# A layer norm scaled on ScalarE, one expert-bias product per phase, and fewer first dummies in a two-layer GNN and MoE kernel

### What is the reference?

```python
x = x + _L0_gnn_ref(_layernorm(x), adj, ...)      # relu(((1+eps) x + adj @ x) @ W1 + b1) @ W2 + b2
x = x + _L0_ffn_ref(_layernorm(x), ...)           # 8 experts, 128 -> 256 -> 128, gelu, sum of the top 2
x = x + _L1_gnn_ref(_layernorm(x), adj, ...)      # graph convolutions over 5 small groups of tokens, fused
x = x + _L1_ffn_ref(_layernorm(x), ...)           # tokens + 8 experts, 128 -> 128 -> 128, weights of the top 2
# an expert of layer 1:  out = out + combine[:, e:e+1] * (gelu(tokens @ w1[e] + b1[e]) @ w2[e] + b2[e])
```

### What does the change do?

- The last normalisation of layer 1 (`norm3`) is applied by ScalarE, as x times rstd plus a shift; VectorE computes the shift, -mean times rstd.
- `weighed` is counted by block, and a weighing waits for the one of its own block two instructions before it rather than for the whole unit; statistics are counted by block too. The bias unit, over both blocks, waits for both.
- Both blocks' routing rows of a phase are turned in one transposition (64 rows) and enter one bias product, 64 x 128 by 64 x 256, against a table with the biases of block 0 and block 1 in separate columns. In layer 1 this product is float32r with high and low parts (`rows_part`, three more VectorE instructions per phase; `split_b2_late` once). The table is a DMA of its own, issued early.
- `WARM` goes from 36 to 14, the other dummies from 24 to 34, and all tables of places are new.

```diff
-WARM = 36
+WARM = 14
 PE_PLACES = [
-    ("idle", 4, -1), ("agg0", 0, -1), ("idle", 6, -1), ("hid0", 0, -1), ("agg0", 1, -1), ("x1", 0, -1),
-    ("agg0", 2, -1), ("agg0", 3, -1), ("idle", 10, -1), ("hid0", 1, -1), ("idle", 2, -1), ("xt", 0, -1),
-    ("idle", 2, -1), ("x1", 1, -1), ("score", 0, 2), ("hid0", 2, 2), ("rows", 0, 11), ("x1", 2, 13), ("hid0", 3, 19),
+    ("idle", 7, -1), ("agg0", 0, -1), ("idle", 5, -1), ("hid0", 0, -1), ("idle", 3, -1), ("x1", 0, -1),
+    ("idle", 13, -1), ("agg0", 1, -1), ("idle", 1, -1), ("agg0", 2, -1), ("xt", 0, -1), ("idle", 5, -1),
+    ("agg0", 3, -1), ("score", 0, -1), ("hid0", 1, 2), ("x1", 1, 7), ("rows", 0, 12), ("xt", 1, 28), ("score", 1, 32),
...
 DVE_PLACES = [
-    ("stats0", 0, -1), ("norm0", 0, -1), ("eps", 0, -1), ("stats0", 1, -1), ("stats0", 2, -1), ("norm0", 1, -1),
-    ("stats0", 3, -1), ("norm0", 2, -1), ("norm0", 3, -1), ("x1", 0, -1), ("stats1", 0, -1), ("gate_w", 0, -1),
-    ("split", 0, -1), ("norm1", 0, -1), ("split", 1, -1), ("xt", 0, -1), ("x1", 1, -1), ("stats1", 1, -1),
+    ("stats0", 0, -1), ("eps", 0, -1), ("norm0", 0, -1), ("stats0", 1, -1), ("norm0", 1, -1), ("stats0", 2, -1),
+    ("gate_w", 0, -1), ("x1", 0, -1), ("norm0", 2, -1), ("stats1", 0, -1), ("stats0", 3, -1), ("norm1", 0, -1),
+    ("norm0", 3, -1), ("xt", 0, -1), ("split", 0, -1), ("split", 1, -1), ("b2", 0, -1), ("gate", 0, -1),
...
             load_w1(0)
+            sp.dma_start(biases[:, :], a["biases"]).then_inc(s["biases_loaded"], 16)
             load_adj(2)
...
+            def norm3(m):
+                act.wait_ge(s["shift_done"], m + 1)
+                for b in range(2):
+                    g = 2 * m + b
+                    last = nc.scalar.activation(normed[3][:, g, :], phase_x(GROUPS + m)[:, b, :], ACT.Identity,
+                                                bias=shift[:, g:g + 1], scale=rstd[3][:, g:g + 1])
+                last.then_inc(ln[3]["normed"], 1)
...
-                if not new:
-                    dve.wait_ge(s["weighed"], u)
...
                 for b in range(2):
                     g = 2 * (p % GROUPS) + b
+                    if not new:
+                        dve.wait_ge(s["weighed"], 2 * u - 1 + b)
...
-                last.then_inc(s["weighed"], 1)
+                    last.then_inc(s["weighed"], 1)
...
                 V.tensor_tensor(rows1[:, to, 0:E], picked[:, to, :], wide(per_total[:, to], 2, E), ALU.mult)\
-                    .then_inc(s["rows_done"], 1)
+                    .then_inc(s["weights_done"], 1)
+                dve.wait_ge(s["weights_done"], m + 1)
+                V.tensor_copy(rows_part[:, to, 0:E], rows1[:, to, 0:E])
+                V.tensor_copy(rows_part[:, to, 2 * E:3 * E], rows1[:, to, 0:E]).then_inc(s["rows_hi_done"], 1)
+                dve.wait_ge(s["rows_hi_done"], m + 1)
+                V.tensor_tensor(rows_part[:, to, E:2 * E], rows1[:, to, 0:E], rows_part[:, to, 0:E].bitcast(F32),
+                                ALU.subtract).then_inc(s["rows_done"], 1)
...
-                for b in range(2):
-                    at = slice((p % GROUPS) * W + b * P, (p % GROUPS) * W + (b + 1) * P)
-                    if p < GROUPS:
-                        last = mm(y_at(u)[:, b * P:(b + 1) * P], rows_t0[:, at], e0_b2[0:ROWS, :],
-                                  start=True, stop=True)
-                    else:
-                        last = mm(y_at(u)[:, b * P:(b + 1) * P], rows_t1[:, at], e_b2[0:ROWS, 1, :],
-                                  start=True, stop=True)
+                rows_t, e_b2_ = (rows_t0, e0_b2) if p < GROUPS else (rows_t1, e1_b2)
+                last = mm(y_at(u), rows_t[:, p % GROUPS, :], e_b2_[:, :], start=True, stop=True)
                 last.then_inc(s["y_done"], 1)
```

More of the change, by code:

```diff
@@ L77 @@
 SMALL = {"g0_b2": (P,), "gate_w": (2, E), "gate_b": (E,), "rank": (E,), "e0_b1": (C0,)}
-MIDDLE = {"e_b2": (2, P), "part_rows": (PARTS,), "fuse_w": (5,), "slot_group": (5,), "slot_token": (2, P)}
+BIASES = {"e_b2": (2, W), "part_rows": (2,)}
+MIDDLE = {"fuse_w": (5,), "slot_group": (5,), "slot_token": (2, P)}
 LATE = {"g1_w1": (5, 2, P), "g1_w2": (5, 2, P), "g1_b1": (2, S), "g1_b2": (P,), "e1_b1": (C1,)}
 PE_PLACES = [
[4 rows of a table removed]
[L88 to L92, removed]
[5 rows of a table added]
+    ("hid1", 1, 84), ("xt", 3, 84), ("score", 3, 89), ("supp_t", 0, 90), ("supp", 0, 94), ("rows", 3, 94),
+    ("xt", 4, 97), ("conv", 0, 97), ("score", 4, 98), ("fuse", 0, 103), ("rows", 4, 106), ("xt", 5, 116),
+    ("score", 5, 122), ("rows", 5, 131), ("xt", 6, 143), ("score", 6, 147), ("rows", 6, 154), ("xt", 7, 157),
+    ("score", 7, 163), ("rows", 7, 169),
@@ L93 @@
 ]
 ACT_PLACES = [
[L95 to L99, removed]
@@ L100 @@
-    ("rows", 4, 49), ("conv", 0, 49), ("xt", 5, 57), ("rows", 5, 66), ("xt", 6, 68), ("rows", 6, 81), ("xt", 7, 83),
-    ("rows", 7, 91),
+    ("ident", 0, -1), ("agg0", 0, -1), ("gate_w", 0, -1), ("hid0", 0, -1), ("split", 0, -1), ("split", 1, -1),
+    ("xt", 0, -1), ("agg0", 1, -1), ("agg0", 2, -1), ("agg0", 3, -1), ("hid0", 1, 1), ("split", 2, 3),
+    ("split", 3, 5), ("rows", 0, 6), ("xt", 1, 13), ("hid0", 2, 19), ("split", 4, 20), ("rows", 1, 24),
[4 rows of a table added]
+    ("rows", 7, 93),
 ]
 DVE_PLACES = [
[11 rows of a table removed]
[11 rows of a table added]
@@ L115 @@
 ]
 POOL_PLACES = [
[3 rows of a table removed]
-    ("rstd3", 1, 0), ("rstd3", 2, 0), ("tokens", 0, 0), ("tokens", 1, 0), ("tokens", 2, 0), ("route", 1, 0),
-    ("rstd3", 3, 0), ("route", 2, 0), ("route", 3, 0), ("tokens", 3, 0),
[4 rows of a table added]
+    ("route", 2, 0), ("tokens", 2, 0), ("tokens", 3, 0), ("route", 3, 0),
 ]
@@ L174, in program @@
         late_in = sb("late_in", [P, sum(size(shape) for shape in LATE.values())])
-        v = {**views(tiny, TINY), **views(small, SMALL), **views(middle, MIDDLE), **views(late_in, LATE)}
+        biases = sb("biases", [2 * ROWS, sum(size(shape) for shape in BIASES.values())])
+        v = {**views(tiny, TINY), **views(biases, BIASES), **views(small, SMALL), **views(middle, MIDDLE), **views(late_in, LATE)}
         g0_b1, g0_b2 = v["g0_b1"], v["g0_b2"]
@@ L196, in program @@
         e1_w2 = sb("e1_w2", [P, C1 * P])
[L197 to L201, removed]
+        b2_part = sb("b2_part", [2 * ROWS, 2, W], BF16)
+        b2_rest = sb("b2_rest", [2 * ROWS, W])
+        e0_b2 = sb("e0_b2", [2 * ROWS, W], BF16)
+        e1_b2_hi = sb("e1_b2_hi", [2 * ROWS, W], F32R)
+        e1_b2 = sb("e1_b2", [2 * ROWS, W], F32R)
         fuse = sb("fuse", [P, 2, P])
@@ L227, in program @@
         xt_lo = sb("xt_lo", [P, PHASES, W], F32R)
+        shift = sb("shift", [P, B])
         score_b = sb("score_b", [P, 2 * PHASES, E])
@@ L245, in program @@
         rows1 = sb("rows1", [P, B, ROWS])
-        rows_t0 = sb("rows_t0", [ROWS, B * P], BF16)
-        rows_t1 = sb("rows_t1", [ROWS, B * P])
+        rows_part = sb("rows_part", [P, B, ROWS], F32R)
+        rows_t0 = sb("rows_t0", [2 * ROWS, GROUPS, P], BF16)
+        rows_t1 = sb("rows_t1", [2 * ROWS, GROUPS, P], F32R)
         hid = sb("hid", [P, H_RING, W])
@@ L283, in program @@
             warm_set pool_consts consts_set ident_done g0_w1_loaded g0_w2_loaded gate_w_hi gate_w_lo eps_done own_done w1_hi_done w1_lo_done
-            b2_step e0_b2_done fuse_step fuse_d fuse_pow fuse_done
+            b2_step e0_b2_done biases_loaded e1_b2_hi_done e1_b2_done fuse_step fuse_d fuse_pow fuse_done
             x_b2_done agg0_ps agg0_done hid0_ps hid0_done x1_first_ps x1_ps x1_first_done x1_done
@@ L287, in program @@
             pick_step order_step chosen_done soft_d soft_e soft_step
-            rows_done rows_ps rows_t_done
-            z_ready gelu_done y_done weighed out_done
+            shift_done weights_done rows_hi_done rows_done rows_ps rows_t_done
+            z_ready gelu_done y_done weighed
             block_eye deg_step deg_pow dinv_done block_row_done norm_ps norm_t_done tok_ps norm_tok_done
@@ L387, in _ @@
             for m in range(GROUPS):
[L388 to L391, removed]
+                for b in range(2):
+                    sp.wait_ge(s["weighed"], 2 * UNITS * (GROUPS + m + 1) - 1 + b)
+                    sp.dma_start(out[2 * m + b], x_out[:, 2 * m + b, :]).then_inc(stored, 16)
             sp.wait_ge(stored, 16 * B)
@@ L436, in rows_copy @@
                 if i < GROUPS:
-                    ins = copy(rows_t0[:, i * W:(i + 1) * W], pc[0:ROWS, 0:P].bitcast(BF16))
+                    ins = copy(rows_t0[:, i, :], pc[0:2 * ROWS, 0:P // 2].bitcast(BF16))
                 else:
                     m = i - GROUPS
-                    ins = copy(rows_t1[:, m * W:(m + 1) * W], pc[0:ROWS, 0:W])
+                    ins = copy(rows_t1[:, m, :], pc[0:2 * ROWS, 0:P])
                 ins.then_inc(s["rows_t_done"], 1)
@@ L482, in gate_w_hi @@
                 copy(gate_part[:, :, 0, :], gate_w[:, :, :]).then_inc(s["gate_w_hi"], 1)
```

(101 more changed lines are left out.)

### Where does the old version spend its time?

One profiled execution on the slowest core, in us unless ns is written; L12 is line 12 of the kernel. 1 busy time (PEld: TensorE's weight loads), 2 busy tenths in 40 slices (PEclk: granted clock), 3 DMA queues, 4 the chain that ended last, 5 costly groups with the idle time before them and its releaser, 6 DMA issues.

```text
span 125.6 us, 2874 instructions; the slowest of 8 cores (124.7 to 125.6 us)
## 1 busy us (share of the span) xinstructions
PE 119.9 (96%) x972; PEld 113.4 (90%) x972; DVE 95.7 (76%) x395; ACT 61.1 (49%) x146; POOL 21.7 (17%) x37
## 2 busy tenths in 40 slices
PE   6999989999999999999999999999999999999790
PEld 4799979998999999999989999999999997999680
DVE  0675878999699869896667775977788878978982
ACT  4005647656545475457526364563574553654430
POOL 4424521600050000222000100462020002004000
PEclk9999999999999999999999999999999999999999
DMA  3799999830000000000000000000000100100101
GB/s 94 179 279 294 294 343 316 297 127 5 3 0 0 0 5 0 0 3 0 5 0 0 0 5 0 0 0 3 0 8 0 42 5 0 42 0 3 42 5 42
DMA packets 5486, 7.66 MB, mean 61 GB/s; under 512 B 736, under 2 KB 3552, under 8 KB 5344
## 3 DMA queue, kind: packets, MB, share of 16 engines
q1 hardware_dynamic: 5184, 7.35, 19.6%
q10 hardware_dynamic: 288, 0.12, 0.4%
HBM read 6.95 MB, written 0.52 MB: 60 GB/s over the span
## 4 chain that ended last, share of the span: by engine, by line
PE 78%; DVE 7%; DMA 5%; SPq 4%; issue 2%; POOL 2%; DVEq 0%; POOLq 0%
PE y L869 33%; PE z L847 9%; PE z L849 9%; PE z L848 9%; DMA x_res<-in_early 5%; PE pa L920 2%; PE pa L1004 2%; DVE x_out L577 2%; PE pc L933 2%; PE y L886 2%; SPq L348 1%; SPq L342 1%; PE pc L945 1%; PE pc L957 1%; PE pb L995 1%
## 5 line engine op out<-in xcount | busy, mean ns | idle before, releaser
L869 PE MATMUL y<-e_w,hid 128*128 128x128 f32 x384 | 54.1, 277 | 0.0
L869 PEld LDWEIGHTS y<-e_w,hid 128*128 128x128 f32 x384 | 48.2, 191 | 1.1 <-DVE x_out L569 0.2
L409 ACT ACTIVATE hid<-z,small 128x256 f32<-128x256 f32 x64 | 28.3, 471 | 27.2 <-PE z L849 27.0
L847 PE MATMUL z<-xt_hi,w_hi 128*128 128x256 f32 x96 | 33.5, 349 | 0.0
L849 PE MATMUL z<-xt_hi,w_lo 128*128 128x256 f32 x96 | 27.2, 283 | 0.0
L848 PE MATMUL z<-xt_lo,w_hi 128*128 128x256 f32 x96 | 27.0, 281 | 0.0
L409 ACT ACTIVATE hid<-z,late_in 128x256 f32<-128x256 f32 x32 | 15.0, 473 | 13.5 <-PE z L849 13.4
L577 DVE SCALAR_TENSOR_TENSOR x_out<-y,rows,x_out 128x128 f32<-128x128 f32 x56 | 17.0, 346 | 3.3 <-PE y L869 2.6
L847 PEld LDWEIGHTS z<-xt_hi,w_hi 128*128 128x128 f32 x96 | 18.3, 191 | 0.5
L848 PEld LDWEIGHTS z<-xt_lo,w_hi 128*128 128x128 f32 x96 | 18.3, 191 | 0.1
L849 PEld LDWEIGHTS z<-xt_hi,w_lo 128*128 128x128 f32 x96 | 18.1, 188 | 0.0
(11 more groups left out here) (150 smaller groups left out, 160.3 us busy)
## 6 DMA issues: line engine op xcount, KB each, us to landing
stage<-in_e_w SPq DMA_DIRECT2D x6, 256.0 KB, 8.7
e_w<-in_e_w SPq DMA_DIRECT2D x6, 256.0 KB, 8.7
late_in<-in_late SPq DMA_DIRECT2D x1, 1412.0 KB, 12.9
x_in<-in_early SPq DMA_DIRECT2D x4, 128.0 KB, 4.6
adj<-in_early SPq DMA_DIRECT2D x4, 128.0 KB, 5.2
out_x<-x_out SPq DMA_DIRECT2D x8, 64.0 KB, 1.6
x_res<-in_early SPq DMA_DIRECT2D x3, 128.0 KB, 6.2
middle<-in_middle SPq DMA_DIRECT2D x1, 262.5 KB, 9.4
```

Source lines behind the costliest of these rows:

```text
L409: nc.scalar.activation(hid[:, c % H_RING, :], z_at(c), ACT.Gelu, bias=bias)\
L847: mm(z_at(c), w1_hi[:, at], xt_hi[:, p, :], start=True, stop=False)
L869: last = mm(y_at(u)[:, b * P:(b + 1) * P], hid[:, (c - halves + 1 + k) % H_RING, b * P:(b + 1) * P], w2[:, t * P:(t + 1) * P], start=(k == ...
```

### How fast was the old version?

| what | value |
|---|---|
| time, median of 3 runs | 128.0 us (127.64 to 128.15) |
| the profiled execution's own time | 127.36 us |
| its span on the slowest core | 125.6 us (cores 124.7 to 125.6) |
| TensorE matmul busy | 119.9 us, 96% |
| VectorE busy | 95.7 us, 76% |
| ScalarE busy | 61.1 us, 49% |
| GpSimd busy | 21.7 us, 17% |
| TensorE's waits for other engines | for warm 1.1 us, for rows 0.9 us, for normed 0.5 us |
| granted TensorE clock | 1.0 of full speed in all of the span |

### Did it help?

Change in run time: +0.68%.

The changed kernel takes 128.8 us (128.75 to 129.17) where the kernel before took 127.9 beside it: a ratio of 1.0068, 95% interval 1.0042 to 1.0095. It is slower by 0.9 us, clear of the noise but under 1%, so by a threshold of 2% the two count as the same; 122.8 was forecast.

A forecast was written before the change was run, and what follows sets the result against it. The prediction took TensorE to bound the kernel: 128.0 - 3.4 (products) - 2.0 (head) + 0.2 (waits) = 122.8 us, with 121.0 to 125.8 in 8 of 10 cases; faster 0.92, the same 0.04, slower 0.04.

The forecast's parts named there:

- TensorE bounds the kernel, so what leaves its list leaves the time: Whole kernel from its first chunk at 18.3 us: TensorE nearly always busy, waits for other engines 2.5 us in all.
- Products, 3.4 us saved: TensorE's bias products and turns: layer 1 biases save 2.1 us, layer 0 biases 0.4, one turn instead of two 0.9.
- Head, 2.0 us saved: Before the first chunk: first transposition about 2.5 us earlier, part given back by split weights and remaining graph products; 2.0 us saved.
- The part on dummies: Start of the head: 21 dummies ahead free TensorE at 4.8 us instead of 8.2; first graph product starts near 6.5.
- Waits, 0.2 us lost: Routing: three more VectorE instructions, about 0.5 us before a turn; ScalarE's scaling takes 2.7 us off VectorE; 0.2 us lost.
- The other side: Early products at 0.18 us, not 0.12, and TensorE waiting 0.8 us in each of eight phases: 129 us; slower 0.04.

### Why was the prediction wrong?

The forecast was 5.2 us faster, 122.8 us; the kernel became 0.9 us slower, 128.8 against 127.9.

**The main cause.** While VectorE computes the routing weights of phase 6 it weighs no `y` product for 4.1 us (2.6 before). The ring of three `y` banks between TensorE and VectorE does not cover that, so TensorE stands still for 1.7 + 0.5 us, and this idleness sent its granted clock from 2.4 to 1.2 GHz for 3.4 us on three of eight cores. Those reached 126.1 to 126.7 us, while the five others ended at 124.7 to 125.4 (before, all eight: 124.7 to 125.6). With dummy products in the idle time and nothing else altered, no core fell in any of ten executions (in each of the changed kernel's four, one to four did) and the time was 127.5 us; with two GpSimd additions moved out of that routing, the wait was 1.2 us, no core fell, and the time was 127.0. The Trainium skill, "TensorE: Matmul & The Clock Gate", section "What's actually happening", gives the two levels and says that the lower one is what an idle array gets; the traces here agree, at idle times of 1.9 to 2.3 us and on some cores only, while those up to 1.8 us brought no fall.

**"TensorE bounds the kernel, so what leaves its list leaves the time."** Right of the kernel before, whose waits for routing were 1.4 us in all (0.3 in phase 6, 1.1 in phase 7). It failed as a rule for the change: the lists set VectorE's absences, and those waits became 3.3 us (2.2 and 1.1). This is the step that failed most: with the clock that the longer wait cost, the term for waits was 2.9 us off, products and head 1.6 us each.

**Products, 3.4 us saved.** It was about 1.8 us. The layer 1 bias product was priced by a float32r piece amid others of its kind, 0.12 us; it holds TensorE for 0.31, where the four pieces held it for 0.64, so four phases save 1.3 us and not 2.1. Layer 0's single product holds it for 0.21 us, as its two did together (the forecast took one to cost half of two): nothing and not 0.4. One turn of the routing rows instead of two saves about 0.5 us over the eight phases and not 0.9.

**Head, 2.0 us saved.** The first chunk did come 1.7 us earlier, median of the cores. (The first 21 dummies took 0.22 us each and not 0.18, and held TensorE until 5.7 us instead of 4.8; the first graph product came at 5.4 to 6.0 us all the same, ahead of the 6.5 forecast.) But the new list takes the second group's hidden and x1 products of the first graph layer (1.75 us) out of the head and puts the first routing scores (0.45) in; 1.3 us of products only moved behind the first chunk. The head gave 0.35 us. The part on dummies was right in its own terms: with 36 of them in the new lists the first chunk comes 2.0 us later and the time is 131.1 us; in the old lists 14 of them bring nothing (128.9 us against 128.2).

**Waits, 0.2 us lost.** It was 1.9 us, and 1.2 us more for the half clock. The three new VectorE instructions of layer 1's routing were seen, 0.5 us each time, but hardly charged: with layer 1's biases as two products again and those instructions gone, the kernel takes 127.8 us, 1.0 less than with them. What was missed is that GpSimd's additions now run beside that routing, where two of VectorE's instructions took 0.61 and 0.70 us instead of 0.17. VectorE's total busy time fell by only 0.4 us (the forecast set 2.7 us of scaling against the new instructions), and the total was not the limit: the one long absence was. Asking for the turn of the rows later in TensorE's list is no cure: the wait then stands whole before the `y` product, and the time was 131.0 us.

**The other side.** The sentence on how it could end slower named new waits for routing, and early products at the slow pace. The first is what happened, in two phases rather than eight. The second happened in part: on the slowest core the first graph product took 1.50 us instead of 0.89, on the others nothing to 0.6 us more. The slow pace that cost most came at 102 us, from idleness in mid-kernel.

**The sum, by the measured terms:** head -0.35, products -1.8, waits +1.9, half clock on the slowest core +1.2: +0.95 us, where 0.9 were measured. The turns and the head are read from the traces and no run took them alone. At full clock the change is worth next to nothing: its gains are eaten by its own waits. What the block-wise waits, the scaling on ScalarE and layer 0's single product give by themselves was not tried.

### What carries over to other kernels?

When TensorE is full and another engine takes its results from a ring of banks, measure the longest absence of that engine from the ring against the ring's depth; once the ring no longer covers it, a microsecond added to such an absence costs TensorE a whole one (here 1.0 us less of absence took the wait from 2.2 to 1.2 us). An idle gap of about 2 us on TensorE can cost more than its own length: here 1.2 us of clock came on top. Where the slowest of eight cores is the metric, one fallen core is enough. Count a head by what lies ahead of the first chunk and what was moved behind it, not by when the chunk starts.

### What did the runs show of the hardware?

- The granted clock fell on some cores only, with the same wait on all: three of eight at 2.2 us in the profile of the changed kernel, five of eight with 36 first dummies. With the old lists and 14 first dummies, three cores fell behind idle times of 1.9, 2.0 and 2.3 us, and one with 1.8 us did not. At waits of 1.1 to 1.5 us no core fell in any profile. Each fall lasted 3.4 us.
- Dummy products into an unused bank kept the clock at full level through the same wait.
- In the first microseconds of a profile the products ran at about half the later pace (in the changed kernel 21 dummies in 4.66 us, 0.22 us each, against 0.12 for the same dummies at 100 us in the run that filled the wait), while the row of granted clock shows 1.0; the pace of the head is read from the products and not from that row.
- A float32r product of 64 rows over 256 columns between products of other kinds held TensorE for 0.31 us; the same columns in a row of float32r products took 0.12 us. The four pieces of the `y` product behind it took 0.46 us instead of 0.36, as they did behind the four float32 bias pieces of the kernel before.
- A VectorE instruction of 128x2 elements took 0.70 us beside a GpSimd addition of 128x256 elements and 0.16 without it.
